# Group 0's queries projected ahead of its keys, one store for a block's turned maxima, and an attention that opens with two maxima

## The diff under test

The last window projects the first 128 query columns (group 0's) before the first 128 key columns, and SyncE stores and reloads these queries before it stores those keys. The maxima of group 0 start two slots (a slot is a quarter of a projection unit) later, and are spread over 26 slots where it was 28. Their result is finished ahead of the last copy of values. The columns of a block's maxima are ordered by half, head and tile of queries rather than by tile, half and head, so that one DMA stores them into the query stack; blocks of half a group (the last two) keep one for each tile. `attend` opens with two units of maxima, and the other four move into its steps. ScalarE drops a wait for the gathered own rows.

```diff
--- before.py
+++ after.py
@@ -109,6 +109,16 @@
+def stack_max_rows(sp, q_stack, lo, hi, turned, stacked):
+
+    if hi - lo == OWN:
+        sp.dma_start(q_stack[KROWS:MROWS, :, :].bitcast(F32), turned).then_inc(stacked, 16)
+        return
+    for i, at in enumerate(range(lo, hi, P)):
+        sp.dma_start(q_stack[KROWS:MROWS, :, at:at + P].bitcast(F32), turned[i * 2 * HG:(i + 1) * 2 * HG, :])\
+          .then_inc(stacked, 16)
+
+
 def load_k_chunk(sp, k_s, k_stack, g, c, loaded):
@@ -139,7 +149,7 @@
         if n == LAST:
-            units[-KD + 1:-KD + 1] = [(n, "q", 0)]
+            units[-KD:-KD] = [(n, "q", 0)]
             units += [(n, "q", u) for u in range(1, KD)]
@@ -153,8 +163,8 @@
     looks = max_units(0, 0, 0, OWN)
-    FIRST_LOOK, AFTER_LOOKS = 5, len(last_units)
-    slots = (AFTER_LOOKS - FIRST_LOOK) * KD
+    FIRST_LOOK, LATER, AFTER_LOOKS = 5, 2, len(last_units)
+    slots = (AFTER_LOOKS - FIRST_LOOK) * KD - LATER
@@ -162,7 +172,7 @@
-        i = (j - FIRST_LOOK) * KD + k
+        i = (j - FIRST_LOOK) * KD + k - LATER
         if not 0 <= i < slots:
@@ -219,7 +229,7 @@
         mhi = over("mhi_a", [P, CHUNKS, HG], hid_at + 384, F32R)
-        mcol = over("mcol_a", [P, CHUNKS, 2, HG], hid_at + 448)
+        mcol = over("mcol_a", [P, 2, HG, CHUNKS], hid_at + 448)
         causal_f = sb("mask_diag", [P, OWN_ROWS])
@@ -381,11 +391,11 @@
-                    store((n, "k", 0))
                     store((n, "q", 0))
                     sp.wait_ge(tr_done, KD * WINDOWS)
                     landed((n, "q", 0))
                     load_q_group(sp, q_s, sh.qs[0], 0, q0_loaded)
+                    store((n, "k", 0))
                     sp.wait_ge(main_done, number[(LAST - 1, "v", TT - 1)] + 1)
@@ -441,9 +451,7 @@
             sp.wait_ge(look_free, len(looks) + 1)
-            for q in range(CHUNKS):
-                sp.dma_start(sh.qs[0][KROWS:MROWS, :, q * P:(q + 1) * P].bitcast(F32),
-                             sh.mturn[q * 2 * HG:(q + 1) * 2 * HG, 0, :]).then_inc(sh.m0_stacked, 16)
+            stack_max_rows(sp, sh.qs[0], 0, OWN, sh.mturn[:, 0, :], sh.m0_stacked)
             for par in range(2):
@@ -607,7 +615,6 @@
                 if n == LAST:
-                    act.wait_ge(hq_done, 2 * WINDOWS)
                     for i, unit in enumerate(late):
@@ -791,8 +798,8 @@
                 dve.wait_ge(mhi_done, 1)
-                nc.vector.tensor_copy(mcol[:, :, 0, :], mhi[:, :, :].bitcast(F32)).then_inc(mcol_done, 1)
-                nc.vector.tensor_tensor(mcol[:, :, 1, :], mrow[:, 1, :, :], mhi[:, :, :].bitcast(F32),
+                nc.vector.tensor_copy(mcol[:, 0, :, :].rearrange("p h q -> p q h"), mhi[:, :, :].bitcast(F32)).then_inc(mcol_done, 1)
+                nc.vector.tensor_tensor(mcol[:, 1, :, :].rearrange("p h q -> p q h"), mrow[:, 1, :, :], mhi[:, :, :].bitcast(F32),
                                         ALU.subtract).then_inc(mcol_done, 1)
@@ -822,8 +829,8 @@
                                 evacuate(last_units[j - 1])
+                    finish_looks()
                     evacuate(last_units[-1])
-                    finish_looks()
                     continue
@@ -904,7 +911,7 @@
                 pe.transpose(ps_look[len(looks) % LOOKS][0:CHUNKS * 2 * HG, 0:P],
-                             mcol[:, :, :, :].rearrange("p q a h -> p (q a h)"), ident[:, :]).then_inc(look_done, 1)
+                             mcol[:, :, :, :].rearrange("p a h q -> p (a h q)"), ident[:, :]).then_inc(look_done, 1)
@@ -933,7 +940,7 @@
                 for k in range(KD):
-                    if kind == "k" and u == 0:
+                    if kind == "k" and u == 0 and n < LAST:
                         pe.wait_ge(ht_split, KD * n + k + 1)
@@ -1019,7 +1026,7 @@
     TAIL = 6
-    OPENING = 6
+    OPENING = 2
     share, at = {n: [] for n in range(len(steps))}, OPENING
@@ -1057,7 +1064,7 @@
         mhi = sb("mhi", [P, 2, QT, HG], F32R)
-        mcol = sb("mcol", [P, 2, QT, 2, HG])
+        mcol = sb("mcol", [P, 2, 2 * QT * HG])
         mturn = sh.mturn
@@ -1103,7 +1110,7 @@
-            return 16 * sum(tiles(a) for a in range(b % 2, b + 1, 2) if a)
+            return 16 * sum(1 if tiles(a) == QT else tiles(a) for a in range(b % 2, b + 1, 2) if a)
@@ -1127,10 +1134,8 @@
                 stand_alone(sp, passed)
-                for q in range(tiles(b)):
-                    tile = slice(blocks[b][1] + q * P, blocks[b][1] + (q + 1) * P)
-                    sp.dma_start(qs[g % 3][KROWS:MROWS, :, tile].bitcast(F32),
-                                 mturn[q * 2 * HG:(q + 1) * 2 * HG, b % 2, :]).then_inc(m_stacked[b % 2], 16)
+                stack_max_rows(sp, qs[g % 3], blocks[b][1], blocks[b][2], mturn[0:2 * HG * tiles(b), b % 2, :],
+                               m_stacked[b % 2])
@@ -1215,7 +1220,7 @@
                     if b == 2:
-                        dve.wait_ge(sh.m0_stacked, 16 * QT)
+                        dve.wait_ge(sh.m0_stacked, 16)
                     elif b > 2:
@@ -1244,8 +1249,11 @@
                 dve.wait_ge(mhi_done, b)
-                nc.vector.tensor_copy(mcol[:, p, 0:n, 0, :], mhi[:, p, 0:n, :].bitcast(F32)).then_inc(mcol_done, 1)
-                nc.vector.tensor_tensor(mcol[:, p, 0:n, 1, :], mrow[:, p, 1, 0:n, :], mhi[:, p, 0:n, :].bitcast(F32),
+                order = "p (a h q) -> p a q h" if n == QT else "p (q a h) -> p a q h"
+                whole = mcol[:, p, 0:2 * n * HG].rearrange(order, a=2, h=HG)
+                halves = [whole[:, i, :, :] for i in range(2)]
+                nc.vector.tensor_copy(halves[0], mhi[:, p, 0:n, :].bitcast(F32)).then_inc(mcol_done, 1)
+                nc.vector.tensor_tensor(halves[1], mrow[:, p, 1, 0:n, :], mhi[:, p, 0:n, :].bitcast(F32),
                                         ALU.subtract).then_inc(mcol_done, 1)
@@ -1290,7 +1298,7 @@
                     n = tiles(b)
-                    pe.transpose(ps[0:2 * HG * n, 0:P], mcol[:, b % 2, 0:n, :, :].rearrange("p q a h -> p (q a h)"),
+                    pe.transpose(ps[0:2 * HG * n, 0:P], mcol[:, b % 2, 0:2 * HG * n],
                                  ident[:, :]).then_inc(unit_done, 1)
@@ -1312,7 +1320,7 @@
                     else:
-                        pe.wait_ge(sh.m0_stacked, 16 * QT)
+                        pe.wait_ge(sh.m0_stacked, 16)
                 s = HG * n + h
                 if s >= SCORE_BANKS:
                     pe.wait_ge(exp_done, s - SCORE_BANKS + 1)

```

## The program it belongs to

```python
def _L0_cond_ref(hidden_states, ...):                  # D = 512, A = 128
    hidden = gelu(hidden_states @ down_W.T + down_b)
    hidden = expert(hidden)[domain] + domain_emb[domain]
    return layernorm(hidden @ up_W.T + up_b + hidden_states)

def _L1_cond_ref(x, ...):                              # 16 heads of 32
    h = layernorm(x, gamma1, beta1)
    Q, K, V = h @ Wq + bq, h @ Wk + bk, h @ Wv + bv
    scores = where(causal, Q @ K.T / sqrt(32), -inf)
    attn = softmax(scores)                             # needs the maximum of each row
    x1 = x + (attn @ V) @ Wo + bo
    h2 = layernorm(x1, gamma2, beta2)
    x2 = x1 + gelu(h2 @ W1 + b1) @ W2 + b2
    return x + gate * (x2 - x)
```

## Baseline

| | |
|---|---|
| median of 3 runs | 559.84 us (551.32 to 561.84) |
| the profiled execution's own time | 552.16 us |
| its span on the slowest core, core 1 | 550.3 us |
| spans of the 8 cores | 537.7 to 550.3 us |
| PE busy | 468.6 us (85%) |
| DVE busy | 293.9 us (53%) |
| ACT busy | 199.1 us (36%) |

### Its profile

One profiled execution on the slowest core, in us unless ns is written; L12 is line 12 of the kernel. 1 busy time (PEld: TensorE's weight loads), 2 busy tenths in 40 slices (PEclk: granted clock), 3 DMA queues, 4 the chain that ended last, 5 costly groups with the idle time before them and its releaser, 6 DMA issues. The chain is left out here.

```text
span 550.3 us, 7636 instructions; the slowest of 8 cores (537.7 to 550.3 us)
## 1 busy us (share of the span) xinstructions
PE 468.6 (85%) x2913; PEld 334.9 (61%) x2913; DVE 293.9 (53%) x582; ACT 199.1 (36%) x457; POOL 164.6 (30%) x128
## 2 busy tenths in 40 slices
PE   0454895996989989599999999999997919999996
PEld 0333675785868778353465456467665717888885
DVE  2776494584591068665548655546411394663243
ACT  2314524124114742023345345655652182314210
POOL 1791927417414420000001100201011475537410
PEclk9966997886887888757888999999985868999999
DMA  7922171190183599520224834600000744332002
GB/s 192 317 92 94 39 231 56 36 290 1 39 184 64 137 217 265 146 62 1 58 60 93 157 74 102 135 1 4 1 2 1 195 98 105 89 91 77 1 1 76
DMA packets 33625, 53.48 MB, mean 97 GB/s; under 512 B 3106, under 2 KB 10402, under 8 KB 33586
## 3 DMA queue, kind: packets, MB, share of 16 engines
q1 hardware_dynamic: 33556, 52.92, 37.6%
q0 software_dynamic: 32, 0.07, 0.0%
HBM read 40.27 MB, written 12.58 MB: 96 GB/s over the span
## 5 line engine op out<-in xcount | busy, mean ns | idle before, releaser
L1196 ACT ACTIVATE probs<-ps_s 128x256 f32<-128x256 f32 (+15 forms) x288 | 83.9, 379 | 122.9 <-PE ps_s L1329 119.6
L1320 PE MATMUL ps_s<-q_stack,k_stack 98*128 98x256 f32 (+15 forms) x288 | 71.0, 341 | 0.6 <-ACT probs L1196 0.5
L1320 PEld LDWEIGHTS ps_s<-q_stack,k_stack 98*128 98x128 f32 x288 | 52.5, 210 | 31.1 <-ACT probs L1196 24.4
L1227 DVE TENSOR_REDUCE mpart<-ps_m 128x1 f32<-128x512 f32 x72 | 48.2, 689 | 36.2 <-PE ps_m L109 36.1
L1171 POOL TENSOR_TENSOR cx<-o_sb,rec_b 128x512 f32<-128x512 f32 (+1 forms) x5 | 5.3, 1057 | 200.9 <-DVE rec_b L1264 200.9
L109 PE MATMUL ps_m<-k_stack,q_stack 96*128 96x512 f32 x120 | 58.6, 494 | 6.1 <-PEq L171 4.0
L1513 POOL TENSOR_TENSOR w_lo<-w_stage,w_hi 128x512 fp32r<-128x512 f32 x32 | 47.5, 1516 | 34.6 <-ACT w_hi L1528 34.6
L1343 PE MATMUL ps_o<-probs,v_all 128*32 128x256 f32 (+15 forms) x576 | 48.7, 413 | 0.4 <-issue 0.2
L1230 DVE CUSTOM_DVE_ANT_0 junk_b<-ps_m,mask_keys 128x512 bf16<-128x512 f32 x48 | 32.4, 690 | 27.9 <-PE ps_m L109 27.3
L1348 PE MATMUL ps_sum<-probs,ones 128*32 128x256 f32 (+15 forms) x576 | 46.9, 401 | 0.0
L109 PEld LDWEIGHTS ps_m<-k_stack,q_stack 96*128 96x128 f32 x120 | 25.5, 214 | 29.6 <-DVE mpart L1227 12.6
(11 more groups left out here) (198 smaller groups left out, 966.1 us busy)
## 6 DMA issues: line engine op xcount, KB each, us to landing
k_stack<-k_scratch SPq DMA_DIRECT2D x48, 256.0 KB, 6.5
k_scratch<-qk_out SPq DMA_DIRECT2D x16, 512.0 KB, 7.5
w_stage<-in_w SPq DMA_DIRECT2D x32, 256.0 KB, 3.5
xtf<-in_xt SPq DMA_DIRECT2D x4, 1024.0 KB, 7.7
xn<-in_x SPq DMA_DIRECT2D x4, 1024.0 KB, 11.1
q_stack<-q_scratch SPq DMA_DIRECT2D x12, 256.0 KB, 6.9
q_scratch<-qk_out SPq DMA_DIRECT2D x4, 512.0 KB, 12.9
nrm<-in_wk SPq DMA_DIRECT2D x1, 1024.0 KB, 15.1
```

What stands on the lines that cost most here:

```text
L1196: nc.scalar.activation(probs[n % PROBS][:, h, off:end], ps_s[(HG * n + h) % SCORE_BANKS][:, off:end], ACT.Exp, scale=SCALE).then_inc(exp_d ...
L1227: nc.vector.tensor_reduce(out, ps[:, :], AX.X, ALU.max).then_inc(unit_free, 1)
L1320: mm = pe.matmul(ps[:, off:end], ks[g % 2][0:MROWS, k // CT, h, k % CT * P:(k % CT + 1) * P], qs[g % 3][0:MROWS, h, off:end], start=True, ...
```

## Forecast, written ahead of the run

TensorE was taken as the limit around the seam, standing still three times; terms of 6.5 us, cut to 5.1 us by the low clock, took the profiled 552.16 us to a predicted 547 us, range 538 to 556.

## Timing with the edit

New time over old: 0.9891, so faster.

| | before | after |
|---|---|---|
| median | 554.89 us (548.24 to 581.39, 26 runs) | 549.7 us (541.5 to 568.29, 26 runs) |
| ratio, after to before | | 0.9891, 95% interval 0.9852 to 0.9931 |
| the profiled execution's own time | 552.16 us | 548.12 us |
| its span on the slowest core | 550.3 us (core 1) | 546.3 us (core 2) |
| spans of the 8 cores | 537.7 to 550.3 us | 529.6 to 546.3 us |

The account below looks back on a forecast made before the run.

Parts of the forecast that it names:

- The queries a unit sooner, the maxima two slots later: Last projection window: group 0's queries stored and loaded about 3 us sooner, so TensorE's 2.80 us wait before its first maximum goes.
- Finishing the maxima ahead of the last value copy: Between projection and attention: finishing group 0's maxima before the last value copy saves about 0.6 us, its 0.69 less overlap.
- One store for four: Between projection and attention: one SyncE store of the turned maxima replaces four, which took 2.83 us, and saves 2.1 us.
- Opening with two: Start of attention: two maxima take 1.19 us where six took 4.64; four return at about 0.6 us each, net 1.0 us.
- The low stretch of the clock keeps its place: Near the seam: the last 3.7 us gained are worked at clock 0.50 instead of 0.81, so are worth 2.3 us.
- The best case: At the seam: shorter idle no longer lets the clock fall; some 18 us run at 0.81, 7 us more, about 539 us.
- The strongest way to slower: At the seam: full DMA lands group 1's queries no sooner, later key loads stall the maxima; about 555 us.

## Review

### Why the prediction was right, and where a step of it was not

The kernel got faster by 1.1% (0.7% to 1.5%), about 6.0 us; forecast were 5.1 us and no change over 2%. The main cause is that TensorE no longer stands still as long at two places around the end of the projection: before the first score matmul of group 0 that is made for the rows' maxima ("the first maximum"), where it waited for group 0's queries, and between the last of these and the first score of attention. The first projection of the last window to the last maximum takes 4.3 us less (52.3 to 48.1), with the low clock that followed the wait, and the last maximum to the first score 5.9 us where it took 12.1. With the projection order alone put back, the gain over the kernel before fell from 1.07% to 0.54% on the same chip, and the median span of all cores rose from 535.7 to 539.9 us, where the kernel before had 542.2. So the order is worth 3 to 4 us, and the seam with the opening 2 to 3.

The total came closer to the forecast than its terms did. By the point where group 1's maxima are turned, inside the first block of attention, the traces show 8.4 us gained where the terms make 5.1. Behind that point a core's time varies by up to 7.5 us within one kernel (131.8 to 139.3 us to the last score), and where the other 2.4 us of the 8.4 went isn't shown. That part is luck.

- **The queries a unit sooner, the maxima two slots later: the whole wait of 2.80 us goes.** It went on all cores, and it was the queries' wait: on every core before, the first maximum began 0.09 us after their load had landed. The size was too small: the interval became 4.3 us shorter in the mean. The mean wait was 3.1 us. On five of eight cores 3.4 or 6.8 us at a clock of 0.50 stood beside it, which the prediction had not seen, as it was read from a core without it; an estimate from these rows, 2.6 us in the mean at 0.50 instead of 0.81, makes it 1.0 us. About 1.3 us were given back at the seam: with the keys put back first and all else changed, last maximum to turn took 50.7 us and not 52.0, with a low stretch of 6.8 to 17.1 us. That leaves 3.0 by the traces, close to the 2.8 forecast, by two errors that cancel.
- **Finishing the maxima ahead of the last value copy saves 0.6 us.** It saved 0.45 us (3.05 to 2.60).
- **One store for four saves 2.1 us.** It saved 2.06 us (4.41 to 2.35 from the turn to the opening). Issue time of SyncE ended that wait, as read: the attention opened 0.8 to 0.9 us after the end of the last store's issue in both kernels.
- **Opening with two saves 1.0 us net.** The first score came 3.6 us sooner, where the forecast was 3.45, and four maxima returned among the scores; their price there was not measured by itself. With this step alone the kernel took 545.83 us beside 543.66, within the noise (0.9978 to 1.0132); its trace shows 0.9 to 1.9 us gained by the turn of group 1's maxima, with a low stretch that was shorter too.
- **The low stretch of the clock keeps its place, so the last 3.7 us are worth 2.3.** This step failed. The stretch was 17.1 us long on all cores after, where it was 20.5 or 23.9, and ended 19.8 to 21.6 us after the last maximum, where it was 25.2 to 26.8. Compared between cores whose clock was alike afterwards, last maximum to turn went from 56.8 to 53.3 us (0.81 up to 296 to 299 us) and from 53.8 to 51.4 us (1.00 from 256 to 260 us): 2.4 to 3.5 us, not 2.3. Over all cores it is 4.1 us, since six cores after and only two before were at 1.00 that early.
- **The best case, that the clock no longer falls.** It fell on all eight cores in every trace, 2.7 to 4.5 us after the last maximum in the kernel after, although TensorE's idle up to the opening had become 4.5 us with only the turn in it.
- **The strongest way to slower, the DMA queues land group 1's queries no sooner.** The kernel after didn't meet it at a clock of 0.81 (opening 4.9 to 5.1 us after the last maximum on every core). But it is real: on a chip where TensorE projected at 1.00, the kernel after with its opening put back to six waited there for exactly this load, 2.1 to 5.9 us. Up to the turn of group 1's maxima the order alone gained 5.8 us there and the seam alone 2.9, and both together 6.8 (an estimate, as the kernel before was not traced at that clock). No trace of the whole change at that clock was taken.

What decides how long the low stretch lasts stays open. It was 17.1 us on most cores with the new seam alone (maxima finished first, one store) and with the opening of two maxima alone, 20.5 us on most with the new seam, the queries first and an opening of six, and 6.8 to 17.1 us with the new seam, the keys first and an opening of two. In that order the attention opened 5.2 to 5.9, 7.4 to 7.8, 5.4 to 9.3 and 4.9 to 5.1 us after the last maximum, with six, two, six and two maxima, and neither of these orders the stretches. The Trainium skill, in "TensorE: Matmul & The Clock Gate", section "What's actually happening", says that the window of the clock's monitor is free-running and isn't reset when a kernel starts, so that the moment of a change varies by 500 ns either way. The traces agree that it varies, but by more: in the kernel before, the fall came 2.5 to 5.3 us after the last maximum, and the stretch was 20.5 or 23.9 us, with the same instructions on every core.

### What to carry to other kernels

Read a wait on all cores, not on the slowest alone: its price can include a stretch of low clock that only some cores show. At a seam between two stages, look at what the queue engine still has to issue (four small stores took 2.83 us to issue, one of the same bytes 0.84) and at what the first instructions of the next stage need that could come later. Before adding up gains in front of such a seam, look at when the last load that the next stage needs lands, and at the clock: with TensorE at 1.00, gains of 5.8 and 2.9 us up to the first block of attention gave 6.8 together.

### What the runs showed of the hardware that was not expected

- On one chip TensorE projected at 1.00 on all cores of two traces, on six of a third and on two of a fourth; in all other traces at 0.81. A core's time follows: the median core of the kernel before was 532.6 us on that chip and 542.2 us on another, 1.8% apart, more than the whole change.
- In the first trace after, the last stage ran at 0.81 on cores 2 to 5 (121 us) and at 1.00 on cores 0, 1, 6 and 7 (110 us). In the trace before all eight cores ran it at 1.00. The Trainium skill, in "TensorE: Matmul & The Clock Gate", section "Seeing it yourself", describes a limiter that takes a whole die to 13/16 of the clock once three of its cores run dense matmuls. The level agrees (0.81); that it takes the whole die doesn't, since cores 0 and 1 ran at 1.00 beside 2 and 3, and the measurement decides.
- After the clock fell at the seam it stayed at 0.50 for 17.1 us in the kernel after, with TensorE 3.8 to 4.0 us busy in each 4 us from 226 us on.
- In the attention of the kernel after, from the turn of group 1's maxima to the last score, the clock fell to 0.50 for 23.9 us on core 6 and not at all on cores 1 and 7, with the same instructions: 137.7 us against 131.8.
